# Expert dispatch in a two-layer transformer: one-hot products or indirect DMA, and who shares PSUM banks

**Profiler page.** How to read it: one execution, slowest core, us unless ns; L and a number is a source line. 1 busy time by engine, 2 the same in 40 slices (tenths; PEclk the granted TensorE clock), 3 DMA queues, 4 the chain that set the end, 5 groups by cost and what they waited for, 6 DMA issues and landing times. The chain is left out here.

```text
span 2344.8 us, 27059 instructions
## 1 busy us (share of the span) xinstructions
PE 1662.7 (71%) x8032; PEld 795.8 (34%) x8032; DVE 1778.5 (76%) x4025; ACT 1330.0 (57%) x2853; POOL 419.1 (18%) x402
## 2 busy tenths in 40 slices
PE   2573763787688767887678767887688867856858
PEld 1121121122452226322462226322462226323527
DVE  1534789698968979698968989698968988489662
ACT  1240883478635785368635785368735785368322
POOL 0001122111300232012310132012310131024000
PEclk8795885799789878999799888899799878966979
DMA  5414121220462023420453023520354003311303
GB/s 102 84 45 76 20 52 23 44 23 1 111 137 43 1 61 104 98 28 1 97 121 73 0 61 105 99 28 1 92 118 77 0 1 104 75 12 37 115 0 95
DMA packets 145925, 138.76 MB, mean 59 GB/s; under 512 B 13208, under 2 KB 129256, under 8 KB 145768
## 3 DMA queue, kind: packets, MB, share of 16 engines
q1 hardware_dynamic: 145774, 136.99, 27.1%
HBM read 115.39 MB, written 21.04 MB: 58 GB/s over the span
## 5 line engine op out<-in xcount | busy, mean ns | idle before, releaser
L692 POOL TENSOR_TENSOR ranks<-back_arena 128x512 f32<-128x512 f32 x256 | 303.8, 1193 | 854.5 <-ACT back_arena L1165 743.5
L1315 DVE TENSOR_REDUCE mx<-PS 128x1 f32<-128x512 f32 x512 | 336.0, 684 | 145.9 <-PE PS L772 142.2
L1136 ACT ACTIVATE back_arena<-PS,ntrial 128x512 bf16<-128x512 f32 x512 | 362.0, 712 | 26.1 <-issue 21.7
L1079 ACT ACTIVATE front_arena<-PS 128x512 f32<-128x512 f32 x512 | 293.0, 613 | 141.5 <-PE PS L784 140.4
L867 PE MATMUL PS<-back_arena 96*128 96x512 bf16 x512 | 217.6, 457 | 128.8 <-ACT back_arena L1136 125.9
L772 PE MATMUL PS<-front_arena 120*128 120x512 f16 x512 | 215.9, 431 | 102.5 <-DMA front_arena<-parts 83.3
L1176 ACT ACTIVATE back_arena<-PS 128x512 f32<-128x512 f32 x256 | 148.7, 596 | 234.4 <-PE PS L931 233.1
L1024 PE MATMUL PS<-xeT,w 128*128 128x128 f32 x1536 | 241.4, 314 | 51.6 <-ACT ye L1214 32.5
L1556 DVE SCALAR_TENSOR_TENSOR back_arena<-PS,back_arena 128x512 f32<-128x512 f32 x256 | 167.4, 687 | 123.5 <-ACT back_arena L1176 121.7
L784 PE MATMUL PS<-front_arena 121*128 121x512 f16 x512 | 198.3, 405 | 67.8 <-DVE mx L1315 30.7
L1024 PEld LDWEIGHTS PS<-xeT,w 128*128 128x128 f32 x1536 | 219.5, 221 | 77.8 <-issue 52.5
(11 more groups left out here) (236 smaller groups left out, 2569.2 us busy)
## 6 DMA issues: line engine op xcount, KB each, us to landing
w<-in_L_ffn_w_kernel SPq DMA_DIRECT2D x128, 344.0 KB, 3.7
front_arena<-parts SPq DMA_DIRECT2D x48, 512.0 KB
wo<-in_L_ffn_wo_kernel SPq DMA_DIRECT2D x64, 320.0 KB, 4.0
parts<-front_arena SPq DMA_DIRECT2D x24, 768.0 KB, 4.6
back_arena<-parts SPq DMA_DIRECT2D x96, 128.0 KB, 6.3
front_arena<-parts SPq DMA_DIRECT2D x48, 128.0 KB
xin<-in_L_attn_x SPq DMA_DIRECT2D x8, 256.0 KB, 15.7
out<-xres SPq DMA_DIRECT2D x8, 256.0 KB, 6.6
```

The lines of the kernel that those rows point to most:

```text
L692: pool.tensor_tensor(work[:, j % 4, :], ranked[:, j % 4, :], far[:, j % 4, :], ALU.subtract).then_inc(rank_masked.sem, rank_masked.one())
L1079: act.activation(probs0[:, w % RING, :], bank(to[0]), ACT.Exp, scale=SCALE0).then_inc(prob0.sem, prob0.one())
L1136: act.activation(junk[:, n % 2, :], bank(4 + at % 2), ACT.Sign, scale=(1.0, FAR)[r], bias=ntrial[:, r, i:i + 1], accum_out=signs[:, r, i:i ...
L1315: dve.tensor_reduce(mx0[:, g:g + 1], bank(to[0]), AX.X, ALU.max).then_inc(tile_maxed.sem, tile_maxed.one())
```

**Timings so far.**

| | before |
|---|---|
| median of 3 runs | 2340.09 us (2336.43 to 2347.21) |
| profiled execution: its own time / its span | 2346.52 us / 2344.8 us |
| PE (TensorE) busy | 1662.7 us, 71%, 8032 matmuls |
| DVE (VectorE) busy | 1778.5 us, 76%, 4025 instructions |
| ACT (ScalarE) busy | 1330.0 us, 57%, 2853 instructions |
| mean granted TensorE clock | 0.842 of full speed |
| DMA | 138.76 MB, mean 59 GB/s |

**Reference program.**

```python
x = x + L0_attn(layernorm(x))    # 16 heads of 8 + 32 rotary-like columns, softmax over 512
x = x + L0_ffn(layernorm(x))     # 8 low-rank experts, mixed by the gates of token 0
x = x + L1_attn(layernorm(x))    # 8 heads; each row keeps its 51 largest scores; gated mixer
x = x + L1_ffn(layernorm(x))     # the part below, per sequence: S=512 tokens, E=8, C=128 slots

logits = einsum('GSM,ME->GSE', x, router_w)
dispatch, combine = gating_top2(logits, C)            # (S, E, C): 0/1 and gate weights
expert_inputs = einsum('GSEC,GSM->EGCM', dispatch, x) # a row of x into each slot
hidden = gelu(expert_inputs @ w0) * (expert_inputs @ w1)      # 128 -> 688
expert_outputs = hidden @ wo                                  # 688 -> 128
out = einsum('EGCM,GSEC->GSM', expert_outputs, combine)
```

**Modification.** The gate-weight matrices go. VectorE computes for each token its two slot numbers (1024 for a dropped one), GpSimd scatters the normalised rows by indirect DMA to a DRAM tensor, SyncE loads them back, and TensorE transposes them. Expert outputs are stored to DRAM, gathered by indirect DMA, and multiplied and added by VectorE. Layer-0 attention has banks 0 and 1 for tiles and 2 for sums, proj and after bank 3, the experts banks 6 and 7; a front_work tile holds what shared front_arena. Expert weights have two slots, whose up and down parts load apart. ORDER is written anew for every engine. The diff, cut:

```diff
-STREAM = 3
+STREAM = 2
...
     "POOL": (
-        "p0 m3 m2*19 f1 m2*3 f1 m2*5 f1 m2*2 p0 m2*4 f1"),
+        "p0 f2 e4*8 m2 m3 m2 m3 m2 m3*2 m2*4 m3*3 m2 m3 m2 m3 m2*9 f1 m2*3 f1 m2*4 f1 m2*6 p0 m2*2"),
...
-        out[n] = (*step, [(filled + i) % 3 for i in range(fill)])
+        out[n] = (*step, [(filled + i) % (2 if maxima else 3) for i in range(fill)])
...
-        dense0 = front_arena[:, 8192:11264].bitcast(F16).rearrange("p (w i t) -> p w i t", w=2, t=S)
+        front_work = sb("front_work", [128, 3904])
+        dense0 = front_work[:, 0:3072].bitcast(F16).rearrange("p (w i t) -> p w i t", w=2, t=S)
...
 # SyncE, after(b) and mid(b), experts(b)
+                if b:
+                    sp.wait_ge(xeT_psum.sem, xeT_psum.at(b, 0))
+                sp.dma_start(xe_rows[:], xe_dram.rearrange("(e s) d -> s e d", e=E1)
+                             ).then_inc(xe_loaded.sem, xe_loaded.dma())
...
                     if n + STREAM < B * E1:
+                        sp.wait_ge(gate_up.sem, gate_up.at(b, 2 * e + 2))
+                        load_up(n + STREAM)
+                    yield
+                    if n + STREAM < B * E1:
                         sp.wait_ge(ye_psum.sem, ye_psum.at(b, e + 1))
-                        load_expert(n + STREAM)
+                        load_down(n + STREAM)
+                    yield
+                    sp.wait_ge(ye_ready.sem, ye_ready.at(b, e + 1))
...
+                    sp.dma_start(ye_dram[e * CAP:(e + 1) * CAP, :], ye[:, e, :]
+                                 ).then_inc(ye_stored.sem, ye_stored.dma())
...
 # GpSimd, mid(b), then a stage of its own, experts(b)
+                for c in range(2):
+                    for t in range(NT):
+                        yield
...
+                        pool.wait_ge(slots_ready.sem, slots_ready.at(b, c + 1))
+                        pool.indirect_dma_start(
+                            xe_dram, bass.IndirectOffsetOnAxis(ap=slots[:, c, t:t + 1], axis=0), xn[1][:, t, :], None,
+                            bounds_check=SLOTS - 1, oob_is_err=False
+                        ).then_inc(xe_scattered.sem, xe_scattered.dma())
+
+            def experts(b):
+                for c in range(2):
+                    for t in range(NT):
+                        yield
+                        pool.wait_ge(ye_stored.sem, ye_stored.at(b + 1, 0))
+                        if b:
+                            pool.wait_ge(out_ready.sem, out_ready.at(b, 0))
+                        pool.indirect_dma_start(
+                            y_rows[:, c, t, :], None, ye_dram, bass.IndirectOffsetOnAxis(ap=slots[:, c, t:t + 1], axis=0),
+                            bounds_check=SLOTS, oob_is_err=False
+                        ).then_inc(y_gathered.sem, y_gathered.dma())
...
 # TensorE, proj(b): one bank instead of two
-                    if i >= 2:
-                        pe.wait_ge(lo0.sem, lo0.at(b, i - 1))
-                    pe.matmul(bank(2 + i % 2), w, xnT[2][:], start=True, stop=True).then_inc(proj0.sem, proj0.one())
+                    if i >= 1:
+                        pe.wait_ge(lo0.sem, lo0.at(b, i))
+                    pe.matmul(bank(3), w, xnT[2][:], start=True, stop=True).then_inc(proj0.sem, proj0.one())
...
 # TensorE, attend(b)
-                if b >= 3:
-                    pe.wait_ge(out_ready.sem, out_ready.at(b - 3, 1))
+                if b:
+                    attended(b - 1)
...
 # TensorE, end of mid(b)
-                        mm = pe.transpose(turned(7)[:, e, :], comb[:, n % 2, e * CAP:(e + 1) * CAP], ident[:])
-                    mm.then_inc(combT_psum.sem, combT_psum.one())
...
-                    pe.matmul(bank(6), xn[1][:, t, :], disp, start=(t == 0), stop=(t == NT - 1)
-                              ).then_inc(disp_used.sem, disp_used.one())
+                        mm = pe.transpose(turned(6 + side)[:, e, :], xe_rows[:, 4 * side + e, :], ident[:])
+                    mm.then_inc(xeT_psum.sem, xeT_psum.one())
...
 # TensorE, experts(b)
-                if b + 2 < B:
-                    attended(b + 2)
...
-                for t in range(NT):
-                    for e in range(E1):
-                        mm = pe.matmul(turned(1)[:, t, :], combT[:, e, t * 128:(t + 1) * 128], ye[:, e, :],
-                                       start=(e == 0), stop=(e == E1 - 1))
...
 # VectorE, end of mid(b)
-                    loose(dve.tensor_scalar(cm, iotas[:], rs[:, 11, t:t + 1], rs[:, 13, t:t + 1],
-                                            ALU.is_equal, ALU.mult))
-                    step(dve.tensor_scalar(comb2, iotas[:], rs[:, 12, t:t + 1], rs[:, 14, t:t + 1],
-                                           ALU.is_equal, ALU.mult))
-                    dve.tensor_tensor(cm, cm, comb2, ALU.add).then_inc(comb_ready.sem, comb_ready.one())
...
-                    dve.tensor_scalar(disp, cm, 0.0, None, ALU.not_equal
-                                      ).then_inc(disp_ready.sem, disp_ready.one())
+                    step(dve.scalar_tensor_tensor(rs[:, 11 + c, :], rs[:, 11 + c, :], -float(SLOTS), rs[:, 9, :],
+                                                  ALU.add, ALU.mult))
+                    dve.tensor_scalar(slots[:, c, :], rs[:, 11 + c, :], float(SLOTS), None, ALU.add
+                                      ).then_inc(slots_ready.sem, slots_ready.one())
...
 # VectorE, end of experts(b)
-                dve.tensor_tensor(xres[1][:].rearrange("p t d -> p (t d)"), bank(1),
-                                  xres[1][:].rearrange("p t d -> p (t d)"), ALU.add
-                                  ).then_inc(out_ready.sem, out_ready.one())
+                dve.wait_ge(y_gathered.sem, y_gathered.at(b + 1, 0))
+                settle()
+                for c in range(2):
+                    for t in range(NT):
+                        ins = dve.scalar_tensor_tensor(xres[1][:, t, :], y_rows[:, c, t, :], rs[:, 13 + c, t:t + 1],
+                                                       xres[1][:, t, :], ALU.mult, ALU.add)
...
-    nc = bacc.Bacc("TRN2", target_bir_lowering=False, num_devices=1, dynamic_dma_scratch_size=2048)
+    nc = bacc.Bacc("TRN2", target_bir_lowering=False, num_devices=1)
```

More of the change, by code:

```diff
@@ L312, in two_layers @@
         ye = sb("ye", [CAP, E1, D])
+        xe_rows = sb("xe_rows", [CAP, E1, D])
+        y_rows = sb("y_rows", [128, 2, NT, D])
+        slots = sb("slots", [128, 2, NT], U32)
         front_arena = sb("front_arena", [128, 12 * 1024])
@@ L338, in two_layers @@
         probs1 = back_arena[:, 4096:8192].rearrange("p (w t) -> p w t", w=RING)
[L339 to L343, removed]
         hid = late_arena[:].rearrange("p (u c s) -> p u c s", u=2, c=FC)
@@ L450, in two_layers @@
         count_psum = signal("count_psum")
[L451 to L455, removed]
+        slots_clear = signal("slots_clear")
+        slots_ready = signal("slots_ready", 2)
+        xe_scattered = signal("xe_scattered", 16 * 2 * NT)
+        xe_loaded = signal("xe_loaded", 16)
+        xeT_psum = signal("xeT_psum", 2)
         xeT_ready = signal("xeT_ready", 2)
-        stream = [signal(f"stream_{n}") for n in range(STREAM)]
+        up_loaded = [signal(f"up_loaded_{n}") for n in range(STREAM)]
+        down_loaded = [signal(f"down_loaded_{n}") for n in range(STREAM)]
         up_psum = signal("up_psum", 2 * E1)
@@ L511, in _, with load_up, load_down @@
                          ).then_inc(ones_rows.sem, ones_rows.dma())
-            def load_expert(n):
-                e, slot = n % E1, n % STREAM
-                ready = stream[slot]
+            sp.wait_ge(zero_ready.sem, 3)
+            sp.dma_start(xe_dram.rearrange("(e s) d -> s e d", e=E1), xe_rows[:]
+                         ).then_inc(slots_clear.sem, slots_clear.dma())
+            sp.dma_start(ye_dram[SLOTS:SLOTS + 1, :], xe_rows[0:1, 0, :]
+                         ).then_inc(slots_clear.sem, slots_clear.dma())
+            def load_up(n):
+                e, slot = n % E1, n % STREAM
+                ready = up_loaded[slot]
+                for dst, src in ((w0[:, slot, 0:FH], a["L1_ffn_w0_kernel"][e]),
+                                 (w1[:, slot, 0:FH], a["L1_ffn_w1_kernel"][e])):
+                    sp.dma_start(dst, src).then_inc(ready.sem, ready.dma())
+            def load_down(n):
+                e, slot = n % E1, n % STREAM
+                ready = down_loaded[slot]
                 for dst, src in (
-                        (w0[:, slot, 0:FH], a["L1_ffn_w0_kernel"][e]), (w1[:, slot, 0:FH], a["L1_ffn_w1_kernel"][e]),
                         (wo[:, slot, 0:FC - 1, :], a["L1_ffn_wo_kernel"][e, 0:128 * (FC - 1), :]
@@ L551, in proj @@
                     for n in range(STREAM):
-                        load_expert(n)
+                        load_up(n)
+                        load_down(n)
                 yield
@@ L695, in mid @@
                 inverse_root(1, b, 0)
-            in_order(ORDER["POOL"], proj, after, mid)
+                for c in range(2):
```

(110 more changed lines are left out.)

106 lines of the change are left out of this document (49 added, 57 removed), and 36 rows, old and new, of the table ORDER.

**Estimate beforehand.** The prediction took VectorE, busy 84% of the steady stretch, to bound the kernel. Its sum was 2340 - 145 (one-hot building) - 50 (idle closed) + 25 (longer chain) = 2170 us, in a range from 2060 to 2330.

**Effect.** Faster: a run takes 6.0% less time than it did.

The changed kernel takes 2197.26 us (median of 4 runs, 2188.49 to 2206.57) against 2338.26 us before (4 runs on the same chip): a ratio of 0.9395, 95% interval 0.9341 to 0.9449, 141 us less. The mean granted TensorE clock was 0.823 of full speed in the profiled execution, 0.842 before.

A forecast was written before the change was run, and what follows sets the result against it.

The forecast's parts named there:

- the three terms of the sum: Changes to the 2340 us: 145 us less VectorE work, 50 us less VectorE idle, 25 us more in the drain.
- VectorE carries the period: Steady stretch: VectorE, busiest engine, sets each batch's time; moving one-hot building off it saves about 18 us per batch, 145 us.
- the 265 of the forecast: Time per batch before the change, about 265 us, from 222 us of VectorE work at 84% busy.
- busy 84% of the period: Steady stretch, 380 to 1180 us: VectorE busy 671 of 800 us, against TensorE 73% and ScalarE 62%.
- The banks close 6 us of idle a sequence: Layer-0 attention no longer alternates with experts or next front; 6 of 40 us VectorE idle per batch close, about 50 us.
- the single-buffered tiles: Layer-0 attention's score tiles, single-buffered after the change: named as standing against the gain, with no time of their own.
- A longer chain for each batch: Rows out, back, expert rows out, gathered: some 25 us more, hidden by the pipeline except in the drain.
- This strongest way to slower: GpSimd's in-order indirect DMAs wait, stalling VectorE's rank phase 30 us per batch: 2410 us; chance of slower overall 0.16.

**Why the prediction came out right, and where its sum was wrong.**

The prediction was 2170 us, in a range from 2060 to 2330. The measured 2197.26 us lies 27 us above it. The direction and the first cause hold. Two of the three terms of the sum were mis-sized, and the second came out near its size by luck, as a net of things that weren't seen.

**VectorE carries the period, so the one-hot building that leaves it counts in full: 145 us.** A period took 256.6 us, not the 265 of the forecast. The work did leave: VectorE's busy time fell by 134 us, 16.8 us a sequence where 18 were forecast. Its worth is less than one to one. With the one-hot building alone cut in the kernel before, the time fell by 67 us for 78 us of VectorE. With all routing work cut to about the new amount, still in the old banks and order, it fell by 90 us for 97 us of VectorE and 99 us of TensorE; a third of that lay in the drain (32 of the 103 us between the profiled executions), not in the periods. With TensorE's routing products alone cut, it fell by 20 us. The same kind of work put back into the changed kernel cost 86 and 108 us for 137 and 152 us. At 0.6 to 0.9 for each microsecond the 134 us are worth an estimated 80 to 120, not 145. The step that failed is the one from "busy 84% of the period" to "sets the whole period": part of VectorE's work lies in stretches where it would have waited for a tile of attention in any case. With the work put back between the row maxima of attention, VectorE's wait for these tiles fell from 185 to 147 us.

**The banks close 6 us of idle a sequence, 50 us in all.** The kernel with the routing work cut leaves 51 us unexplained, about the forecast; an estimated 22 to 33 of them are VectorE work that it still had. What is left is the balance of two large terms of opposite sign, and the sum had priced neither, so that the term came near is luck. Two tile banks instead of three for layer-0 attention, alone in the kernel before, made it 163 us slower (2500.33 us): TensorE's wait for VectorE to empty a bank rose from 1.3 to 118.7 us. The prediction named the single-buffered tiles and gave them nothing. The projections of the next sequence, which with a bank and a tile of their own run between the steps of attention, are worth 220 us at most: put behind attention again, in the changed kernel, they made it 2417.22 us, some of it through a lower granted clock (0.766 against 0.823) and through the one bank of the front. The 90, 163 and 220 us sum to 2337 - 90 + 163 - 220 = 2190 us, close to the 2197 measured; but they were measured in two layouts, and terms of such size need not add, so the closeness is no proof.

**A longer chain for each batch, 25 us in the drain.** It was smaller, and the other end was left out. In the last sequence, from the counts of the router to the last rows turned for the experts, it took 24.0 us before and 23.4 us after, scatter and load included; only behind the experts did store, gather and multiply-adds add 9 us (from the copy of the last expert rows to the end, 8 us before and 17 after). The rest of the drain was shorter by more than that. The fill grew by 32 us, which the sum didn't have: the first attention stands alone there. Two tile banks alone, in the kernel before, lengthened the fill by 27 us. The 64 exps of the first attention, before and then after:

```profile
L1079 ACT ACTIVATE front_arena<-PS x64: 591/597/628, 90.0 to 148.4; 128x512 f32<-128x512 f32 x64
```

```profile
L1120 ACT ACTIVATE front_arena<-PS x64: 591/597/604, 106.1 to 186.6; 128x512 f32<-128x512 f32 x64
```

From the first to the last start that is 58 us against 80 with two banks. The first row maximum starts 8 us later (85.1 against 77.0 us): the six projections ahead of it, now through one bank, take 18.5 us instead of 7.2.

**GpSimd, issuing sixteen indirect DMAs for each sequence in order, stalls VectorE's search: 2410 us.** This strongest way to slower didn't come. GpSimd's rows in the changed kernel, and the operation of VectorE that takes the result of GpSimd's subtraction (columns: busy us, mean ns, then idle just before it, and what ended that):

```profile
L748 POOL DMA_INDIRECT y_rows<-ye_all,slots x64 | 64.6, 1010 | 172.6 <-DMA ye_all<-ye 155.6 <-issue 17.1
L736 POOL DMA_INDIRECT xe<-late_arena,slots x64 | 63.7, 996 | 45.8 <-DVE slots L1680 30.7 <-issue 13.2 <-DVE back_arena L1504 1.0
```

```profile
L1496 DVE MAX8 back_arena<-ranks 128x8 f32<-128x512 f32 x256 | 168.1, 682 | 0.7
```

GpSimd did wait, 156 us for stored expert rows and 31 us for slots, but the 256 first MAX8 operations of the search waited 0.7 us in all, as in the kernel before. GpSimd, busy 24% of the span, could wait in order without the search losing time.

So the main cause of the 141 us, by measurement, is the routing work that left: 90 us in the kernel before with most of it cut, and 67 us with VectorE's one-hot building alone cut. At most 51 us, net, come from the new layout. That the projections inside attention (up to 220 us) outweigh there the third tile bank that was given up (163 us) is argued from two kernels and not shown in one. What the indirect DMAs cost by themselves wasn't measured apart. In the trace the waits for their results fall in the last sequences: VectorE waited 17.0 us for gathered rows and TensorE 20.8 us for the rows loaded back, both in the last one, and SyncE's queue 78 us for scatters in the last two.

**What to carry to other kernels.**

A busy share of 84% doesn't make each microsecond of that engine worth one of time: measured, it was 0.6 to 0.9, and one small kernel with that work cut tells. Its granted clock has to be read too: with TensorE's routing products cut, the clock fell from 0.842 to 0.808 of full speed and TensorE's busy time by 58 us, where 130 were counted. When a change moves several buffers at once, price each move from the stretch in which it acts, because a small net (at most 51 us) can hide a cost like the 163 us and a gain like the 220 us measured here. A stage that depends on nothing that runs now (here the next sequence's projections) is worth trying inside the longest stage that leaves its engines gaps; there it cost nothing that showed, and outside 26 us a sequence, the price of the front's one bank and of the lower clock included.

**What the hardware showed that was not expected.**

A tiny operation of VectorE took twelve times its usual time beside GpSimd. In seven of the eight sequences one 128x4 operation on the way to the slot numbers took 1.98 to 2.00 us; the same operation takes 0.16 us otherwise. The timelines of GpSimd and VectorE in the changed kernel at one of them (start us, us taken):

```profile
1247.33 1.06 POOL L736 DMA_INDIRECT xe<-late_arena,slots  x1 [2.40 <-DVE slots L1680]
1248.42 1.17 POOL L723 TENSOR_TENSOR ranks<-back_arena 128x512 f32<-128x512 f32 x1
```

```profile
1247.64 1.98 DVE L1676 SCALAR_TENSOR_TENSOR rs<-rs 128x4 f32<-128x4 f32 x1
1249.65 0.16 DVE L1678 SCALAR_TENSOR_TENSOR rs<-rs 128x4 f32<-128x4 f32 x1
```

It began 0.3 us after the scatter's issue and ended at 1249.62 us, with the subtraction behind it at 1249.59. The Trainium skill ("SBUF — State Buffer", section "Who interferes with whom") says that a VectorE instruction with two inputs from SBUF contends with a GpSimd instruction that reads SBUF, and that the loser blocks. The trace agrees for the subtraction: 3.7 us earlier a 128x32 operation of VectorE (start 1243.91) that began 0.14 us into another subtraction took 1.06 us instead of 0.19, and ended with it. It doesn't for the scatter's issue alone. In the eighth sequence no subtraction stood behind the scatter, and the same operations took their 0.16 us inside it:

```profile
2120.12 1.06 POOL L736 DMA_INDIRECT xe<-late_arena,slots  x1 [14.22 <-DVE slots L1680]
```

```profile
2120.43 0.16 DVE L1676 SCALAR_TENSOR_TENSOR rs<-rs 128x4 f32<-128x4 f32 x1
2120.63 0.16 DVE L1678 SCALAR_TENSOR_TENSOR rs<-rs 128x4 f32<-128x4 f32 x1
```

So the long wait comes with a subtraction queued behind the scatter; why it begins 0.8 us before the subtraction's own row stays open. The same page's section "SBUF: two separate sides" warns of the opposite case: while VectorE runs an operation in a mode that takes both ports, GpSimd can't write the descriptors of its DMAs. No run here shows it: the 64 scatters took 966 to 1204 ns on GpSimd, the 64 gathers 992 to 1104, beside a VectorE that is busy 86% of the time in the steady stretch.
